# Cross-attention on one core: a reordered DVE sequence and one copy of VW moved to ScalarE

### What is the reference?

```python
# L0: grouped-query attention, 32 heads of width 8 over 8 key/value heads
q, k, v = x @ Wq + bq, ctx @ Wk + bk, ctx @ Wv + bv
attn = softmax(q @ k.T / sqrt(8) + mask)
x = layernorm((attn @ v) @ Wo + bo + x) * gamma + beta
# L1: two cross-attention layers, 16 heads of width 128, one learned extra key and value per head
for i in (1, 2):
    h = layernorm(x) * scale + offset
    qh, kh, vh = h @ wq + bq, ctx @ wk + bk, ctx @ wv + bv
    kh, vh = concat(kh, bias_k), concat(vh, bias_v)
    x = x + (softmax(qh @ kh.T / sqrt(128)) @ vh) @ wo + bo
# MLP
h = layernorm(x) * scale + offset
x = x + gelu(h @ w_fc1 + b_fc1) @ w_fc2 + b_fc2
```

### What was edited?

In six iterations of `tile0`, the lower half of the first head's `VW` is copied by ScalarE (`vw_even0`, right after `vw_odd`) and no longer by DVE. DVE's list gets a new order: the maximum of the next tile's first half stands where that copy was, its subtraction follows the second half's mask addition, and then come the moments, the second head's copy and the normalisation.

```diff
@@ block.scalar
+            def vw_even0(h, hp, w):
+
+                act.wait_ge(vw_mm, h + 1)
+                rows_to = slice(S2 * (w % 2), S2 * (w % 2) + S2)
+                nc.scalar.copy(VW[rows_to, 0::2, hp, :].rearrange("p b a d -> p b (a d)"), vw_ps(0, w)[0:S2])\
+                    .then_inc(vw_even_out, 1)
+
             def tile0(b, p, last=False):
...
                 pT0_copy(i, 2)
                 if next_tile:
                     vw_odd(h1, hp, w1)
+                    vw_even0(h1, hp, w1)
                 pT0_copy(i, 3)
@@ block.vector, tile0
                     bias_v_add(h2, w2, 0)
                     masked0(i + 1, 1 - p, 0)
                     residual0(i - 1)
-                    vw_even(h1, hp, w1)
+                    max0(i + 1, 1 - p, 0)
                     masked0(i + 1, 1 - p, 1)
+                    sub0(i + 1, 1 - p, 0)
                     moments0(i - 1)
-                    max0(i + 1, 1 - p, 0)
+                    vw_even(h2, hp, w2)
                     normal0(i - 1)
-                    sub0(i + 1, 1 - p, 0)
-                    vw_even(h2, hp, w2)
                     if last:
```

### Where does the old version spend its time?

One profiled execution on the slowest core, in us unless ns is written; L12 is line 12 of the kernel. 1 busy time (PEld: TensorE's weight loads), 2 busy tenths in 40 slices (PEclk: granted clock), 3 DMA queues, 4 the chain that ended last, 5 costly groups with the idle time before them and its releaser, 6 DMA issues.

```text
span 371.5 us, 6437 instructions
## 1 busy us (share of the span) xinstructions
PE 356.2 (96%) x2164; PEld 277.3 (75%) x2164; DVE 274.2 (74%) x443; ACT 187.4 (50%) x352; POOL 80.8 (22%) x154
## 2 busy tenths in 40 slices
PE   7899999999998999999999999999999999999996
PEld 6678788788776666666678889875667675779896
DVE  1696977977979797989984567647888999484451
ACT  2357667667666433333357787754243337444220
POOL 1040504504414205122110100000111143516000
DMA  7981421421400432300002576611000000000001
GB/s 218 352 211 46 162 75 51 157 75 52 146 26 0 172 113 80 149 0 0 0 2 64 151 227 184 198 30 57 0 3 0 0 0 1 2 0 30 28 2 56
DMA packets 19479, 28.97 MB, mean 78 GB/s; under 512 B 6112, under 2 KB 14976, under 8 KB 19072
## 3 DMA queue, kind: packets, MB, share of 16 engines
q1 hardware_dynamic: 18368, 28.35, 23.9%
q10 hardware_dynamic: 1088, 0.31, 0.4%
HBM read 27.58 MB, written 1.08 MB: 77 GB/s over the span
## 4 chain that ended last, share of the span: by engine, by line
PE 63%; DVE 20%; ACT 5%; DMA 5%; issue 4%; POOL 2%; DVEq 0%; ACTq 0%; POOLq 0%
PE bank L1306 21%; PE s_banks L1306 18%; PE s_banks L1311 4%; PE s_banks L1312 4%; PE s_banks L1313 4%; PE bank L1374 3%; PE bank L1634 2%; PE bank L1312 2%; PE bank L1313 2%; PE bank L1311 2%; DVE mx L1120 2%; DMA xT<-in_xT_dram 2%; DVE sx L1116 2%; DMA BQ<-key_terms 2%; DVE mx L943 2%
## 5 line engine op out<-in xcount | busy, mean ns | idle before, releaser
L1306 PE MATMUL bank<-VW,pT 128*128 128x256 f32 (+1 forms) x256 | 59.6, 385 | 2.5 <-ACT pT L747 1.2
L1306 PE MATMUL s_banks<-AC,hT 128*128 (+1 forms) x124 | 56.2, 594 | 0.5 <-ACT hT L660 0.5
L1306 PEld LDWEIGHTS bank<-VW,pT 128*128 128x128 f32 x256 | 47.2, 190 | 12.1 <-ACT pT L747 2.4
L747 ACT COPY pT<-bank 128x512 f32<-128x512 f32 x32 | 17.5, 588 | 57.6 <-PE bank L1634 57.5
L1306 PEld LDWEIGHTS s_banks<-AC,hT 128*128 128x128 f32 x124 | 23.1, 190 | 23.1 <-issue 21.7
L438 POOL TENSOR_TENSOR ve<-mv,eps 128x1 f32<-128x1 f32 x20 | 4.0, 200 | 157.0 <-DVE mv L886 157.0
L1306 PE MATMUL s_banks<-ctxT,ring 128*128 128x256 f32 x144 | 35.1, 384 | 0.0
L1306 PE MATMUL bank<-ring,vT 128*128 128x256 f32 x128 | 32.6, 380 | 0.0
L1306 PEld LDWEIGHTS s_banks<-ctxT,ring 128*128 128x128 f32 x144 | 26.2, 190 | 5.0 <-issue 2.0
L1003 DVE COPY VW<-bank 64x512 f32<-64x512 f32 (+1 forms) x32 | 21.8, 682 | 9.5 <-PE bank L1306 9.0
L935 DVE TENSOR_TENSOR scores_sb<-s_banks,mask 128x1024 f32<-128x1024 f32 x16 | 19.5, 1216 | 12.3 <-PE s_banks L1306 12.3
(11 more groups left out here) (166 smaller groups left out, 801.4 us busy)
## 6 DMA issues: line engine op xcount, KB each, us to landing
ring<-in_heads_dram SPq DMA_DIRECT2D x20, 512.0 KB, 3.5
ring<-in_heads_dram SPq DMA_DIRECT2D x24, 256.0 KB, 3.1
BQ<-key_terms SPq DMA_DIRECT2D x8, 512.0 KB, 3.8
fc<-in_fc_dram SPq DMA_DIRECT2D x2, 1024.0 KB, 5.9
X<-in_x_tok_dram SPq DMA_DIRECT2D x1, 1024.0 KB, 11.1
out_dram<-X SPq DMA_DIRECT2D x8, 128.0 KB, 2.0
xT<-in_xT_dram SPq DMA_DIRECT2D x1, 768.0 KB, 12.4
w<-in_w_dram SPq DMA_DIRECT2D x2, 320.0 KB, 6.1
```

What stands on the lines that cost most here:

```text
L747: nc.scalar.copy(pT[:, 4 * g:4 * g + 4], pT_ps[g][:, :].rearrange("p (j t) -> p j t", j=4))\
L1306: return nc.tensor.matmul(out, lhsT, rhs, start=(k == 0), stop=(k == n - 1), **kw)
```

### What were the times without the change?

| what | value |
|---|---|
| median of 3 runs | 373.31 us |
| profiled execution, its own time | 373.32 us |
| profiled execution, span | 371.5 us |
| TensorE busy | 356.2 us (96%) |
| DVE busy | 274.2 us (74%) |
| ScalarE busy | 187.4 us (50%) |
| GpSimd busy | 80.8 us (22%) |
| chain that ended last: TensorE, DVE, ScalarE | 63%, 20%, 5% |

### What did the forecast say?

The prediction took TensorE as the heads stage's bound; -0.3 us for odd tiles, +0.8 for even ones and -0.6 to -1.0 at the end summed to "about nothing": 373.2 us, range 371.8 to 374.6.

### What happened to the run time?

The edit hardly moved the run time (-0.36%).

The changed kernel takes 372.03 us (median of 17 runs, 371.51 to 372.61) against 373.09 us for the kernel before (17 runs, 372.41 to 375.33). The ratio is 0.9964, with a 95% interval from 0.9954 to 0.9974: a gain of 0.36%, about 1.3 us; the medians lie 1.06 us apart. The time is inside the predicted range, but the prediction had said "about nothing", and the gain is real.

What follows compares the result with a forecast made beforehand.

Steps and rivals of the forecast that it cites:

- ScalarE's second copy delays TensorE by about 0.4 us per tile: Heads stage, second VW product: it needs both halves gone from the bank, so TensorE stands about 0.4 us per tile.
- The two even tiles before the last lose 0.8 us: Even tiles: TensorE's 3.60 us of gapless work hides DVE's gain, so ScalarE's delay is pure loss, some 0.8 us.
- The odd tiles' wait of 0.49 us is about eaten by the delay, -0.3 us for three tiles: Odd tiles: the transpose's 0.49 us wait for the exponential goes three times, TensorE's delay about eats it; sum -0.3 us.
- At the end of the stage DVE's 1.0 us counts less what TensorE's delay takes, 0.6 to 1.0 us: Last transposes, waiting 0.79 us for DVE: about 1.0 us sooner, less TensorE's delay, a gain of 0.6 to 1.0 us.
- DVE would be 1.0 us sooner at the end, with some 0.35 us lost again ahead of the normalisation: Stage end: DVE saves a 0.68 us copy and 0.71 us standing, gives some 0.35 us back before the normalisation.
- What follows only shifts with it: Behind the heads stage: the work after it moves with the stage's end and otherwise does not change.

### Why was the prediction wrong in its sum?

The main cause of the gain: DVE no longer stops for the first VW product and copies it, so in the last of the six changed passes its list is finished in time for TensorE, which had waited there twice. (A pass is one iteration over a tile, from the first transposes of its exponentials to those of the next.) The stage's last transposes wait for DVE's product `o`. Counted from the start of that last pass, DVE began it at 16.20 us before the change and at 15.04 us after it: 1.16 us sooner, of the 1.21 us that the whole stage gained. With the change in that one pass alone the kernel took 372.05 us, with the change in all passes but that one 373.13 us, beside 373.07 us for the kernel before. With the copy moved to ScalarE and DVE's old order otherwise kept it took 371.62 us; with the new order and the copy left on DVE 372.68 us, no measurable gain over all runs (ratio 0.9994, interval 0.9981 to 1.0008). Counted in the same way, DVE began `o` at 14.75 us with the copy moved alone and at 16.66 us with the order alone. So beside the moved copy the reordering earns nothing and costs 0.29 us.

By itself the reordering is not worthless. Either half alone takes away the wait ahead of the first transposes of a tile, and the order alone does it without a second copy on ScalarE: its first five passes took 68.60 us, against 69.82 us before and 69.77 us with the copy moved. What it cannot do is bring DVE sooner to the end of the stage, where pass 6 and what follows took 0.46 us more than before.

- **ScalarE's second copy delays TensorE by about 0.4 us per tile: right in kind, too large in size.** The times it was read from, a copy ending at 67.55 us against weights that loaded at 67.27 us, give 0.28 us. From the last transposes of a pass's weights to the transposes of its output it was 4.67 us before and 5.02 us after in the odd tile at 67 us (66.94 to 71.61, 66.56 to 71.58); the six passes read 0.26 to 0.36 us, 1.93 us in all. The weights load 0.07 us after ScalarE's copy ends, at 67.25 against 67.18 us. The Trainium skill, on the page "Perfetto Trace Analysis", section "Matmuls", says that independent groups of products should rotate through PSUM banks, so that one is emptied while the next runs. The trace agrees as far as it goes: the kernel writes both VW products of a pass to one bank, and in the changed kernel the second's weights load 0.07 us after that bank is emptied; no run here gave the two products different banks.
- **The two even tiles before the last lose 0.8 us: right, a little less.** They lost 0.34 and 0.33 us. Their first transposes wait for no exponential, before or after.
- **The odd tiles' wait of 0.49 us is about eaten by the delay, -0.3 us for three tiles: a step that failed in size.** The wait was read too small and the delay too large. The idle time printed beside the transposes counts from the modelled end of the products before. Counted by starts, four transposes follow the four before them after 0.44 us when nothing waits, and before the change they took 71.61 to 72.69 = 1.08 us: a wait of 0.64 us. The three waits were 0.57, 0.64 and 0.47 us, 1.68 us and not three times 0.49; the delays in these tiles were 0.26, 0.35 and 0.35 us, 0.96 us and not three times 0.4. So the odd tiles gained 0.31, 0.29 and 0.12 us, 0.72 us in all.
- **At the end of the stage DVE's 1.0 us counts less what TensorE's delay takes, 0.6 to 1.0 us: the step that failed in its reasoning.** The delay takes nothing there. The prediction saw one wait of TensorE for DVE, ahead of the last transposes, and left out another. The last changed pass is an even one, but the last batch has no query projection behind it, so its first transposes waited for the exponential as in an odd tile, and longest of all. The timeline of the kernel before has it:

```profile
112.96 0.60 PE L1394 MATMUL bank<-ident,vo 128*128 128x128 f32 x4
...
114.19 0.66 PE L1374 MATMUL bank<-ident,scores_sb 128*128 128x128 f32 x4 [0.62 <-ACT scores_sb L600]
```

  By starts that is 1.23 - 0.44 = 0.79 us. TensorE's delay of 0.26 us in this pass fell into that wait and vanished in it. The pass became 0.59 us shorter and the end another 0.57 us: together 1.16 us, all that DVE gained, with nothing taken off. The last transposes still wait 0.27 us for DVE in the changed kernel, so DVE sets the time there in both.
- **DVE would be 1.0 us sooner at the end, with some 0.35 us lost again ahead of the normalisation: right in kind and near in size.** It was 1.16 us sooner. The normalisation waits 0.29 us for GpSimd in the changed kernel. That loss is the reordering's: with the old order the normalisation follows a maximum, does not wait, and the end of the stage is 2.31 us long instead of 2.60.
- **What follows only shifts with it: right.** 247.3 us before and 247.2 us after.

The terms as written, -0.3, +0.8 and -0.6 to -1.0, add up to a gain of 0.1 to 0.5 us, and the forecast of 373.2 us, 0.1 us under 373.31, took the least of it. As measured they add up to -0.72 + 0.67 - 1.16 = -1.21 us. Against the middle of the sum (-0.3 us) the odd tiles make 0.42 us of the miss, the end 0.36 us and the even tiles 0.13 us, all to the same side.

What is only argued: how much of DVE's gain is the gap of 0.71 to 0.78 us ahead of its copy and how much the 0.68 us of the copy itself. The runs moved both together.

### What carries over to other kernels?

An in-order engine that copies a result for another engine pays the copy and the wait for it, and everything behind it in its list pays too: look for the copy with idle time printed ahead of it, and for an engine that is free at just that moment. Before a wait is called an odd or even tile's, walk through the first and the last pass of the loop, since what hides the wait (here a query projection) may be missing there. Read waits on TensorE by the distance between starts, compared with the same pair where nothing waits, and test a change that moves two things one at a time, stage by stage: here the moved copy carried the gain at the end of the stage, where the new order cost a little, while in the first five passes the new order alone was the better one. An estimate from these lengths: the new order without the moved copy in the first five passes (68.60 us), and the moved copy with the old order in the last (12.92 + 2.31 us), make 83.83 us, 1.46 us less than the changed kernel's 85.29. No run tried it.

### What did the hardware show besides?

**TensorE's clock after a wait.** With the new order and DVE's own copy, TensorE waited 1.91 us for DVE at the end of the stage of the profiled execution: in the three microseconds from 114 to 117 us it was busy for 0.70, 0.00 and 0.39 us, still at a granted clock of 1.00. Then the clock reads 0.50, the lower of its levels of 1.2 and 2.4 GHz, in each microsecond from 117 to 120 us, 0.79 in the next, and 1.00 from 121 us on; TensorE was busy throughout those four microseconds. Up to the first addition of the key terms the stretch took 116.61 to 125.05 = 8.44 us, against 6.85 us in the kernel before, whose waits of 0.62 and 0.79 us left the clock at 1.00. The Trainium skill, on the page "TensorE: Matmul & The Clock Gate", section "What's actually happening", says that the slow clock is the default and that activity releases it; this trace agrees. So in this execution a wait on TensorE of 1.91 us cost 1.6 us beyond its length. Not every execution of that kernel paid it: seven of its eleven runs have a mean clock of 1.000 over the whole execution and took 372.10 to 373.06 us. The four with 0.995 took 373.82 to 374.26 us, and only for the profiled one of them is it shown where the clock fell.

**GpSimd beside DVE.** GpSimd's multiplication by gamma takes twice as long before as after; the timelines of before and of after:

```profile
70.31 1.64 POOL L458 TENSOR_TENSOR z<-z,rows 128x256 f32<-128x256 f32 x1 [0.60 <-DVE z L891]
```

```profile
70.73 0.74 POOL L458 TENSOR_TENSOR z<-z,rows 128x256 f32<-128x256 f32 x1 [0.60 <-DVE z L899]
...
70.78 1.22 DVE L951 TENSOR_REDUCE mx<-scores_sb 128x16 f32<-128x1024 f32 x1
```

Before, it ran beside DVE's subtraction, which reads two operands from SBUF; after, beside a maximum, which reads one. With the old order and the moved copy it ran beside the subtraction again and took 1.65 us. The contention did not go, it moved: in the changed kernel GpSimd's later addition of a bias to `X` (at 73.10 us) runs beside the next subtraction and takes 1.71 us, where it took 0.72 us before the change (at 73.58 us). The Trainium skill, on the page "SBUF — State Buffer", section "Who interferes with whom", says that a DVE instruction with two SBUF inputs contends with a GpSimd instruction that reads SBUF; the three traces agree. Here the multiplication costs nothing: in these passes the chain that ended last does not run through it.
